# Tokens padded from 252 to 256 in a relative-position attention kernel: windows of 16 queries, token blocks of 128 rows, stores of four windows

### What does this kernel compute?

```python
y = conv(x, W) + b                                  # (64, 252, 128)
h = relu((y - mean(y)) * gamma * rsqrt(var(y) + EPS) + beta)
z = layernorm(h)
q, k, v = z @ Wq + bq, z @ Wk + bk, z @ Wv + bv     # by head
p = pos_emb @ Wp + bp                               # 511 positions
bd = rel_shift((q + bias_v) @ p.T)[..., :T] * scale # each query reads a window of p, one further on
scores = ((q + bias_u) @ k.T) * scale + bd
h = h + softmax(scores) @ v @ Wo + bo
return h + ffn(layernorm(h))                        # ffn as the kernel computes it: layernorm(h) itself
```

### What was edited?

T stays 252, but queries, keys and the normalised tokens are laid out with 256 places for each item; the four places behind are zero before the layernorm. A window is 16 queries x 8 items = 128 rows and 267 columns at a pitch of 288 numbers, so a head has 16 windows instead of 18, and a store takes four. Token blocks are 128 rows instead of 126. The score products take all 256 keys (VectorE reads 252 of them). The position table is moved by 4 columns, with the zeros in front. The output of the second block of an item has 124 rows and is stored in two pieces.

```diff
+        self.TP = 256
+        self.TT = self.TP // 2
+        self.SHIFT = self.TP - self.T
-        self.WIN = 14
-        self.GROUPS = self.T // self.WIN
+        self.WIN = 16
+        self.GROUPS = self.TP // self.WIN
         self.WROWS = self.WIN * self.B
         self.WCOLS = self.T + self.WIN - 1
-        self.PITCH = 280
-        self.CHUNK = 3
+        self.PITCH = 288
+        self.CHUNK = 4
...
-        q_stack = sb("q_stack", [STACK, Q_SLOTS, s.T, s.B], F32R)
-        k_stack = sb("k_stack", [STACK, K_SLOTS, s.B, s.T], F32R)
+        q_stack = sb("q_stack", [STACK, Q_SLOTS, s.TP, s.B], F32R)
+        k_stack = sb("k_stack", [STACK, K_SLOTS, s.B, s.TP], F32R)
...
-        nc.scalar.activation(pos_f[:, 0:s.P], y_p[1][:, 0:s.P], ACT.Identity, bias=biases[:, 2:3]).then_inc(pos_biased, 1)
+        nc.scalar.activation(pos_f[:, s.SHIFT:s.PW], y_p[1][:, 0:s.PW - s.SHIFT], ACT.Identity, bias=biases[:, 2:3])\
+          .then_inc(pos_biased, 1)
...
+            nc.gpsimd.memset(h_t[:, :, :, s.T:s.TP], 0.0).then_inc(pads_cleared, 1)
...
-                nc.scalar.activation(h_t[:, n, :], y[:, NT * n:NT * (n + 1)], ACT.Relu, bias=norm[:, 1:2],
+                nc.scalar.activation(h_t[:, n, :, 0:s.T], y[:, s.NT * n:s.NT * (n + 1)].rearrange("p (b t) -> p b t", b=2),
+                                     ACT.Relu, bias=norm[:, 1:2],
...
-            op(e_t[:, n % 2, :], e_p[n % 2][:, 0:2 * s.T]).then_inc(done, 1)
+            op(e_t[:, n % 2, :], e_p[n % 2][:, :]).then_inc(done, 1)
...
-                sp.dma_start(dram(out, (batches.start * s.T + a * s.TT) * s.D, [[s.D, s.TT], [s.T * s.D, 4], [1, s.D]]),
-                             h_tiles[:, a, batches, :]).then_inc(out_stored, 16)
+                for first, end in OUT_ROWS[a]:
+                    sp.dma_start(dram(out, (batches.start * s.T + a * s.TT + first) * s.D,
+                                      [[s.D, end - first], [s.T * s.D, 4], [1, s.D]]),
+                                 h_tiles[first:end, a, batches, :]).then_inc(out_stored, 16)
...
-                window = s.T - s.WIN * (g + 1)
+                window = s.TP - s.WIN * (g + 1)
...
-                    last = nc.tensor.matmul(s_p[n % 2][0:s.TT, s.T * i:s.T * (i + 1)],
+                    last = nc.tensor.matmul(s_p[n % 2][0:s.TT, s.TP * i:s.TP * (i + 1)],
```

More of the change, by code:

```diff
@@ L57, in __init__ @@
         self.H, self.DK = pos_bias_u.shape
-        self.TT = self.T // 2
+        self.TP = 256
+        self.TT = self.TP // 2
+        self.SHIFT = self.TP - self.T
         self.BLOCKS = 2 * self.B
@@ L62, in __init__ @@
         self.TOKENS = self.B * self.T
+        self.NP = 2 * self.TP
+        self.PADDED = self.B * self.TP
         self.SCALE = float(self.DK) ** -0.5
@@ L65, in __init__ @@
         self.PW = 512
-        self.WIN = 14
-        self.GROUPS = self.T // self.WIN
+        self.WIN = 16
+        self.GROUPS = self.TP // self.WIN
         self.WROWS = self.WIN * self.B
         self.WCOLS = self.T + self.WIN - 1
-        self.PITCH = 280
-        self.CHUNK = 3
+        self.PITCH = 288
+        self.CHUNK = 4
         assert self.D == PARTS and self.H * self.DK == self.D and self.T == 252 and self.B == 8 and self.ALL == 64
-        assert self.WROWS <= PARTS and (self.WROWS - 1) * self.PITCH + self.WCOLS <= self.group_step()
+        assert self.WROWS == PARTS and self.SHIFT >= 0 and (self.WROWS - 1) * self.PITCH + self.WCOLS <= self.group_step()
     def group_step(self):
@@ L89, in build @@
         norm = sb("norm", [PARTS, 2])
-        y = sb("y", [PARTS, s.TOKENS])
+        y = sb("y", [PARTS, s.PADDED])
         w_qkv = sb("w_qkv", [PARTS, 3, s.D])
@@ L105, in build @@
             sbm, _, semm = opener(nc, middle)
-            parts = sbm("parts", [PARTS, 2, 2, s.TOKENS], F32R)
+            parts = sbm("parts", [PARTS, 2, 2, s.PADDED], F32R)
             v_sb = sbm("v_sb", [PARTS, s.B, 2, s.H // 2, s.VW])
             h_sb = sbm("h_sb", [s.TT, s.BLOCKS, s.D])
-            xn_t = sbm("xn_t", [PARTS, s.PAIRS, s.NT])
+            xn_t = sbm("xn_t", [PARTS, s.PAIRS, s.NP])
             q_loaded = [semm(f"q_loaded{i}") for i in range(Q_SLOTS)]
@@ L571, in _ @@
         sum_steps(0, sums[:, 0, :], summed)
-        nc.vector.memset(pos_f[:, s.P:s.PW], 0.0).then_inc(pos_padded, 1)
+        nc.vector.memset(pos_f[:, 0:s.SHIFT], 0.0).then_inc(pos_padded, 1)
         dve.wait_ge(weights_loaded, 16 * 15)
@@ L591, in _ @@
           .then_inc(own_shift_ready, 1)
-        nc.vector.tensor_reduce(own[:, s.PAIRS:s.PAIRS + 1], y[:, :], AX_X, ALU.add).then_inc(own_step, 1)
+        nc.vector.tensor_reduce(own[:, s.PAIRS:s.PAIRS + 1], y[:, 0:s.TOKENS], AX_X, ALU.add).then_inc(own_step, 1)
         dve.wait_ge(pos_cut, 1)
@@ L654, in project_block @@
 def project_block(nc, s, w_qkv, biases, ident, eps, y, norm, h_sb, xn_t, parts, v_sb, q_stack, q_loaded):
-    NT = s.NT
+    NT = s.NP
     with ExitStack() as ctx:
         sb, ps, sem = opener(nc, ctx)
-        h_t = sb("h_t", [PARTS, s.PAIRS, NT])
+        h_t = sb("h_t", [PARTS, s.PAIRS, 2, s.TP])
         xn = sb("xn", [s.TT, s.BLOCKS, s.D])
@@ L675, in project_block @@
         v_set = sem("v_set")
+        pads_cleared = sem("pads_cleared")
         h_ready = sem("h_ready")
@@ L725, in turn_h @@
                 pe.wait_ge(h_ready, n + 1)
+                if n == 0:
+                    pe.wait_ge(pads_cleared, 1)
                 wait(pe, h_copied, n - 1)
                 for block_ in range(4):
+                    c = s.TT * (block_ % 2)
                     last = nc.tensor.matmul(h_p[n % 2][0:s.TT, PARTS * block_:PARTS * (block_ + 1)],
-                                            h_t[:, n, s.TT * block_:s.TT * (block_ + 1)], ident[:, :], start=True,
+                                            h_t[:, n, block_ // 2, c:c + s.TT], ident[:, :], start=True,
                                             stop=True, is_transpose=True)
@@ L870, in attend_block @@
     DVE_COPIES = N - s.B
-    EW = 2 * PARTS
+    EW = s.TP
     VALUES_AFTER = range(8, FIRST, 4)
@@ L874, in attend_block @@
     KEYS_OF = (PARTS, s.T - PARTS)
+    OUT_ROWS = (((0, s.TT),), ((0, 112), (112, s.T - s.TT)))
     with ExitStack() as ctx:
@@ L883, in attend_block @@
         inverse = sb("inverse", [s.TT, E_SLOTS, 2])
-        e_t = sb("e_t", [PARTS, 2, 2 * s.T])
+        e_t = sb("e_t", [PARTS, 2, 2 * s.TP])
         warm = sb("warm", [PARTS, 1])
@@ L1023, in _ @@
                 a, batches = quarter(f)
-                sp.dma_start(dram(out, (batches.start * s.T + a * s.TT) * s.D, [[s.D, s.TT], [s.T * s.D, 4], [1, s.D]]),
-                             h_tiles[:, a, batches, :]).then_inc(out_stored, 16)
-            sp.wait_ge(out_stored, 16 * QUARTERS)
+                for first, end in OUT_ROWS[a]:
+                    sp.dma_start(dram(out, (batches.start * s.T + a * s.TT + first) * s.D,
+                                      [[s.D, end - first], [s.T * s.D, 4], [1, s.D]]),
+                                 h_tiles[first:end, a, batches, :]).then_inc(out_stored, 16)
+            sp.wait_ge(out_stored, 16 * (QUARTERS // 2) * (len(OUT_ROWS[0]) + len(OUT_ROWS[1])))
         @block.gpsimd
@@ L1070, in project_values @@
                         c = PARTS * (2 * b + j)
-                        first = s.T * b + PARTS * j
+                        first = s.TP * b + PARTS * j
                         last = nc.tensor.matmul(o_p[0:keys, c:c + PARTS], xn_t[:, p, first:first + keys], wv_sb,
@@ L1083, in turn_weights @@
                     for i in range(2):
-                        c = s.T * j + s.TT * i
+                        c = s.TP * j + s.TT * i
                         last = nc.tensor.matmul(e_p[n % 2][:, c:c + s.TT],
@@ L1215, in add_positions @@
                 for i, b in enumerate(batches):
-                    nc.vector.tensor_tensor_reduce(x_neg[:, n % 2, i, :], s_p[n % 2][0:s.TT, s.T * i:s.T * (i + 1)],
+                    nc.vector.tensor_tensor_reduce(x_neg[:, n % 2, i, :], s_p[n % 2][0:s.TT, s.TP * i:s.TP * i + s.T],
                                                    bd[:, head % BUFFERS, a, b, :], scale=-1.0, scalar=3.0e38,
```

### What does the profiler show before the change?

The page is one execution under the profiler, slowest core; times in us unless marked ns, Lnnn a source line. Parts: engine busy times, 40 slices in busy tenths (PEclk is TensorE's granted clock), DMA queues, the critical chain, the costliest instruction groups (busy, mean ns, idle before and its releaser), DMA issues.

```text
span 413.8 us, 5724 instructions; the slowest of 8 cores (401.0 to 413.8 us)
## 1 busy us (share of the span) xinstructions
PE 331.0 (80%) x1779; PEld 267.2 (65%) x1779; DVE 224.7 (54%) x581; ACT 166.7 (40%) x479; POOL 141.3 (34%) x91
## 2 busy tenths in 40 slices
PE   1949998999999848657387799778698696969980
PEld 1737886888888734447276677666587585857770
DVE  0335979979800257443326466366464574655454
ACT  2125154020200258436235556355554474633623
POOL 0046282289960032402213324233232232333400
PEclk9978999999999957785676889969889697897996
DMA  7720440440210000899998988989898998883003
GB/s 181 231 41 2 158 160 0 158 160 0 46 33 3 2 1 0 119 148 217 178 187 187 204 194 177 206 190 192 187 184 181 203 195 181 218 197 101 0 2 100
DMA packets 44267, 53.01 MB, mean 128 GB/s; under 512 B 4407, under 2 KB 42134, under 8 KB 43598
## 3 DMA queue, kind: packets, MB, share of 16 engines
q1 hardware_dynamic: 44238, 52.65, 56.9%
HBM read 27.50 MB, written 18.13 MB: 110 GB/s over the span
## 4 chain that ended last, share of the span: by engine, by line
DMA 31%; PE 17%; SPq 5%; DVE 4%; ACT 4%; issue 2%; ACTq 0%; DVEq 0%
DMA scratch_scores<-raw_sb 19%; DMA bd<-scratch_scores 9%; PE o_p L1103 8%; SPq L122 4%; DMA q_stack<-parts 4%; PE s_p L1061 3%; PE e_p L1085 2%; PE raw_p L1051 1%; PE raw_p L1115 1%; ACT parts L784 1%; SPq L989 1%; DVE y L1230 1%; ACT h_sb L1191 1%; DVE stats L1238 1%; PE h_p L728 1%
## 5 line engine op out<-in xcount | busy, mean ns | idle before, releaser
L1039 POOL TENSOR_TENSOR e_sb<-e_sb,inverse 126x504 f32<-126x504 f32 x64 | 65.7, 1027 | 152.4 <-DVE inverse L1207 152.4
L1103 PE MATMUL o_p<-e_t,v_sb 128*32 128x126 f32 x512 | 77.8, 303 | 22.9 <-DVE y L1230 14.8
L372 PE MATMUL gram_p<-x_parts 128*128 128x512 f32 x336 | 83.3, 356 | 2.1 <-DVE x_parts L548 2.1
L1164 ACT ACTIVATE e_sb<-x_neg,neg_max 126x252 f32<-126x252 f32 x128 | 63.5, 501 | 50.7 <-DVE neg_max L1217 46.0
L1103 PEld LDWEIGHTS o_p<-e_t,v_sb 128*32 128x32 f32 x512 | 56.5, 122 | 37.1 <-issue 34.0
L1217 DVE CUSTOM_DVE_ANT_0 x_neg<-s_p,bd 126x252 f32<-126x252 f32 x128 | 48.4, 415 | 54.7 <-DMA bd<-scratch_scores 49.4
L372 PEld LDWEIGHTS gram_p<-x_parts 128*128 128x128 f32 x336 | 62.8, 188 | 13.1 <-DVE x_parts L548 3.1
L1157 ACT ACTIVATE raw_sb<-raw_p 112x265 f32<-112x265 f32 x128 | 42.3, 386 | 54.5 <-PE raw_p L1051 54.4
L313 POOL TENSOR_TENSOR x_raw<-x_raw,m_rows 128x3200 f32<-128x3200 f32 (+2 forms) x6 | 39.6, 6612 | 55.0 <-DMA x_raw<-in_x_rest 29.9
L1061 PE MATMUL s_p<-k_stack,q_stack 96*126 96x252 f32 x128 | 49.1, 472 | 10.4 <-DVE neg_max L1217 7.0
L1061 PEld LDWEIGHTS s_p<-k_stack,q_stack 96*126 96x126 f32 x128 | 35.3, 323 | 25.3 <-issue 14.2
(11 more groups left out here) (169 smaller groups left out, 312.8 us busy)
## 6 DMA issues: line engine op xcount, KB each, us to landing
scratch_scores<-raw_sb SPq DMA_DIRECT2D x48, 347.8 KB, 9.8
bd<-scratch_scores SPq DMA_DIRECT2D x32, 496.1 KB
x_raw<-in_x_rest SPq DMA_DIRECT2D x4, 1600.0 KB, 7.2
q_stack<-parts SPq DMA_DIRECT2D x24, 126.0 KB, 7.1
k_stack<-parts SPq DMA_DIRECT2D x24, 126.0 KB, 6.9
x_raw<-in_x_rest SPq DMA_DIRECT2D x1, 1536.0 KB, 16.4
x_in<-in_x_own SPq DMA_DIRECT2D x2, 512.0 KB, 11.8
out<-h_sb SPq DMA_DIRECT2D x4, 252.0 KB
```

The source lines that it names most:

```text
L372: nc.tensor.matmul(gram_p[bank][:, 0:2 * lags * s.D], high, data[:, t + lag:t + lag + lags, :, :].rearrange("p t a c -> p (t a c)"), start ...
L1039: nc.gpsimd.tensor_tensor(data, data, inverse[:, n % E_SLOTS, :].unsqueeze(2).to_broadcast([s.TT, 2, s.T]), ALU.mult).then_inc(normed, 1)
L1103: last = nc.tensor.matmul(o_p[rows, place:place + s.TT], v_sb[:, b, j, head // 2, cols], e_t[:, n % 2, c:c + s.TT], start=(j == 0), stop=( ...
L1164: nc.scalar.activation(e_sb[:, n % E_SLOTS, a, 0:s.T], x_neg[:, n % 2, a, :], ACT.Exp, scale=-1.0, bias=neg_max[:, n % 2, a:a + 1], accum_ ...
```

### How long did it take before?

| | before |
|---|---|
| time, median of 3 runs | 406.85 us (405.1 to 408.58) |
| span of the profiled execution (slowest core) | 413.8 us (cores 401.0 to 413.8) |
| first stage and second stage | up to about 172 us |
| attention, transfers under way | about 172 to 375 us |
| last steps and output | about 375 to 414 us |
| PE, PE weight load busy | 331.0 us (80%), 267.2 us (65%) |
| DVE, ACT, POOL busy | 224.7 us, 166.7 us, 141.3 us |
| moved by DMA | 53.01 MB |

### What was predicted before the run?

The prediction took the DMA transfers to bound the attention, nearly, in a loop of store, load and step. It summed 406.9 + 4 - 8 - 5 to about 398 us, with 386 to 409 in 8 cases of 10.

### What happened to the run time?

Faster: a run takes 5.6% less time than it did.

The kernel after took 387.65 us (median of 4 runs, 382.65 to 401.8) beside 407.72 us for the kernel before in the same measurement (405.1 to 412.65): a ratio of 0.944, with a 95% interval of 0.938 to 0.950. The forecast was 398 us with a range of 386 to 409: the right side, and less than half of the gain. The gain of 5.6% is about three times the spread of the kernel before (1.9%). The profiled execution had a span of 380.8 us, where that of the kernel before had 413.8 us.

What follows compares the result with a forecast made beforehand.

Steps and rivals of the forecast that it cites:

- the transfers nearly bound the attention: Attention, about 200 us with transfers running: 16 DMA engines 90 to 94% busy at 191 to 195 GB/s, PE 76 to 83%.
- 2% more traffic would be 4 us more at an unchanged rate: Window stores and loads in the attention: 2048 rows instead of 2016 per head, 0.02 x 200 = 4 us more.
- rows at a pitch of 1152 instead of 1120 bytes may be written a little faster: Rows of the window stores in the attention: possibly written faster at the larger pitch, counted as nothing.
- part of the wait of 5.7 us per load goes: DMA queue in the attention: the store a load waits for lies a half ahead instead of two thirds, shortening the wait.
- 256 columns may run like the 266 of the window products, for 5 us off the end: Score products on PE: 128 x 0.11 = 14 us of PE go, about 5 us of it off the end.
- the DMA share rises from 0.92 to 0.96 at most: DMA engines while transfers run in the attention: fuller because waits on stores shrink, giving 0.04 x 200 = 8 us.
- 4 - 8 - 5 = -9 us: Whole kernel: 4 us more for traffic, 8 us less from DMA share, 5 us less from the score products.

### Why was the prediction wrong in size?

**The main cause.** The attention is bound by the DMA engines, and two properties of the transfers, which came with the change, let them finish the same traffic sooner: the rows of a store begin on multiples of 64 bytes, and a load covers 128 partitions instead of 126. With both taken away together the kernel took 0.984 of the time before (0.973 to 0.994) instead of 0.944, so they are about 4 of the 5.6 points. In the profiled executions the stretch of the transfers (the mean of eight cores, from the first row of a store to the last of a load) was 202 us before the change, 168 after it, and 189 with both taken away. The summed time of the rows tells the same: 187 us for each of 16 engines before, 167 after, 187 with both taken away, with rows of a load at 67.6, 56.3 and 68.9 ns and rows of a store at 77.9, 67.3 and 77.3 ns on average. In engines that are nearly always busy this sum follows the stretch, so it is the same finding in other units and not a second proof; the evidence is in the runs that take the properties away.

**What the two properties are.** First, the alignment. A pitch of 288 numbers gives 1152 bytes, and windows of 16 queries move each next window by 64 bytes less than whole pitches. With a pitch of 284 numbers (1136 bytes) and nothing else changed the kernel took 0.992 of the time before (0.987 to 0.997), and a store row took 82.3 ns; with 304 numbers (1216 bytes, a multiple of 64 again) it took 0.943 (0.923 to 0.963), with a core median (the median span of single cores) of 384.9 us beside 385.9 for the unchanged kernel after on that chip. In the kernel before, 288 instead of 280 numbers gave only 1.2%; there windows of 14 queries shift by 56 bytes, so that only one window in eight is aligned. In core medians the alignment is worth 3.0% of the time (0.973 against 0.943), in the slowest core up to 4.8 (0.992 against 0.944); the ratios compared come from different measurements. Why an unaligned row costs more was not tried, and whether 32 bytes would do was not either. The runs show only that it costs more, for the loads that run beside the stores too (63.9 ns instead of 56.3).

Second, a load covers 128 partitions instead of 126. The trace holds 15 landing events for a load over 126 partitions and 16 for one over 128, 112 or 16; the Trainium skill ("DMA: Bandwidth & Descriptors", section "Why a DMA increments its semaphore by 16 and not by 1") reads that as 14 and 16 engines. The time agrees in direction: with loads over only 126 of the 128 partitions the kernel took 7.2 us more in the core median (393.1 against 385.9 us), although it moved less, and the stretch of the transfers was 182 us instead of 174 on the same chip. The size fits in part by luck. At the row times of the kernel after, 14 engines instead of 16 are 7 us more (64 against 57), which was the forecast of that run; but its load rows were slower (65.4 ns), and with them the same working gives 75 against 60. The mean DMA share of eight cores from 215 to 300 us was 0.94, and 0.98 in the kernel after on that chip. The trace does not tell which engine moved a row, so the number of engines rests on the landing events and that section.

**Step by step.**

- That the transfers nearly bound the attention: right, and the DMA rate is the number that moved, from 194 to 234 GB/s between 215 and 300 us (mean of eight cores).
- That 2% more traffic would be 4 us more at an unchanged rate: the step that failed. The rate did not stay; it rose by a fifth, and the stretch of the transfers, 2% more traffic included, became 34 us shorter. The step took total bytes as the price and not the time of a row and the number of engines that share the rows. Two signs of the engines were in the trace before, loads over 126 partitions and loads without a landing time; nothing in it showed the part of the alignment.
- That rows at a pitch of 1152 instead of 1120 bytes may be written a little faster, with "I count nothing for it": the right thing to look at and the biggest term, put at zero. It measured 12 us in the core median (3.0% of about 404 us), and about 8 us where the loads covered 126 partitions (0.961 against 0.981).
- That part of the wait of 5.7 us per load goes: right. The wait of the queue on stores fell from 91.3 us to under 10, and it was 17 us with the pitch and the loads put back, while it was 74.6 to 94.7 us in every variant of the kernel before. But part of it only moved: the same queue's wait for copied windows rose from 15.7 to 57.2 us. And it was not worth its own length: that variant with most of the wait gone is only 1.6% faster than before (0.6 to 2.7%). No run changed the order of stores and loads alone.
- That 256 columns may run like the 266 of the window products, for 5 us off the end: wrong. They took 466 ns, 252 columns took 472, and what comes behind the last load became 4 us longer (33 to 37 us). The difference from the window products (361 ns) is not one of columns. Their weight loads differ as well (327 ns for the score products, 216 for the window products, in the kernel after); what makes the difference was not tried.
- That the DMA share rises from 0.92 to 0.96 at most: about right in the mean of eight cores, 0.98, and too low for the slowest core, 1.02 to 1.05.
- The sum of the counted terms, 4 - 8 - 5 = -9 us, is near what the rest of the change gave with pitch and loads put back: 1.6% of 417 us, 7 us. That agreement is worth little, as one of the terms (PE) was wrong.

**What stays open.** The parts don't add up exactly. Alignment alone costs 3.0% of the time, the loads alone 1.8% (0.961 against 0.943), both together 3.8% (0.981). So beside the other property each costs less than alone. In the slowest core the pitch alone cost more (4.8%) than both together (4.0%), but those runs were made on different chips. Cutting a load in two to reach 16 engines gave 1% in the kernel before and cost 1 to 2% in the kernel after, whichever way it was cut, so the second transfer hid what was asked there. The remaining 1.6 points come with all else that the change brings (fewer and longer stores, loads a whole half behind them, fewer window products); these were not tried one by one.

### What carries over to other kernels?

Where the DMA engines are the limit, don't price a change by its bytes alone: ask what it does to the time of a row and to the number of engines that share the rows, and look whether a row of the issue table has no landing time or fewer landing events than its neighbours. Try a number of partitions that 16 divides, even if it means more padding (128 instead of 126 was worth about 7 us here), and choose pitches and block offsets together, so that every row of a store begins on a multiple of 64 bytes; in the kernel before, the pitch alone gave only 1.2%. A long wait of a queue beside nearly full engines can be a symptom: here 74 us of wait on stores went away without the two properties, and only about 7 us of time with it (1.6%, 0.6 to 2.7).

### What did the runs show of the hardware?

- Rows of 1068 bytes stored to DRAM at starts that are multiples of 64 bytes took 67 to 72 ns on average (pitches of 1152 and 1216 bytes; median 52 to 53), and 82 ns at a pitch of 1136 bytes (median 57), or 77 ns (median 55) where the loads covered 126 partitions.
- A load over 126 partitions left 15 landing events and one over 128 left 16, and the kernel with the smaller loads was the slower one, by 7 us over 32 loads (core medians 393.1 and 385.9 us).
- Score products of 96 rows with 256 columns took 466 ns (granted clock 0.92), and with 252 columns 472 ns (granted clock 0.87), beside 357 to 361 ns for the window products with 266 to 268 columns.
